# A recurrent scan on TensorE: the turned w leaves out a half block's last step, which VectorE adds, and TensorE sums the rows in PSUM

## What was changed

The w of a block is now turned three times: part 0 when steps 0 to 2 are written, part 1 when steps 0 to 6 are, part 2 with all eight at the start of the next block. The share of the half block's last step, which parts 0 and 1 leave out, is added by VectorE, from an edge of coefficients that TensorE picks out of one row of the stored coefficients (`make_edge`, with a matrix that is zero but for one row) and ScalarE copies. TensorE puts the value rows into the bank with an identity matmul (`start_rows`), adds both states' reads of keys and queries there, and both outputs into another bank; ScalarE copies the base rows of a half block (`copy_base`) and one output instead of two. VectorE makes the prediction with one reduction over four rows: two of the base and two of the correction. The layout of w is by step, then batch. `kq` gets a third part, a copy of the first, so that both states' keys and queries can lie in two orders. The reads of older blocks run with the newest block's coefficients first. The diff, cut to its core; lines that it takes away stand in the kernel above:

```diff
-            cross = [(k, x) for k in range(n) for x in range(2)]
+            cross = [(k, x) for k in reversed(range(n)) for x in range(2)]
             for i, (k, x) in enumerate(cross):
                 steps[i * SPAN // len(cross)].append(("cross", k, x))
-            for i, (k, x) in enumerate(cross[:-2]):
-                steps[i * SPAN // len(cross) + 2].append(("read", k, x))
+            for i, (k, x) in enumerate(cross):
+                if k < n - 1:
+                    steps[min(i * SPAN // len(cross) + 1, BLK - 1)].append(("read", k, x))
...
+            def start_rows(n):
+                if n >= 2:
+                    pe.wait_ge(base_ready, 2 * (n - 2) + 2)
+                return pe.matmul(acc[n % 2][:, 0:3 * P].rearrange("p (c r) -> p c r", c=3), c.ident[:, :],
+                                 v3[:, n, :].unsqueeze(1).broadcast_to([P, 3, P]), start=True, stop=True,
+                                 skip_group_check=True)
+            def read_rows(n, k, x, times):
+                return pe.matmul(accr[n % 2][:, x:x + 2, times, :], s.wt[:, k, x, :], s.cross[:, k, x, 0:2, times, :],
+                                 start=False, stop=True, skip_group_check=True)
+            def read_out(n, k, x):
+                return pe.matmul(outr[n % 2], s.wt[:, k, x, :], s.cross[:, k, x, KIND_O, :, :],
+                                 start=(k == max(0, n - 2) and x == 0), stop=True, skip_group_check=True)
...
+            def turn_w(n, part):
+                pe.wait_ge(w_ready, BLK * n + (HALF - 1, BLK - 1, BLK)[part])
                 for x in range(2):
+                    ins = pe.transpose(wtb[:, x * P:(x + 1) * P], w[:, x, 0, n, :, :].rearrange("p t b -> p (t b)"),
                                        c.ident[:, :])
                 ins.then_inc(wt_ready, 1)
+            def read_near(n):
+                pe.wait_ge(wt_out, turns(n, 0))
+                for x in range(2):
+                    pe.wait_ge(x_out, stored[n, "near", n, x])
+                    ins = pe.matmul(accr[n % 2][:, x:x + 2, SECOND, :], s.wt[:, n, x, :], s.near[:, n % 2, x, 0:2, :, :],
+                                    start=False, stop=True, skip_group_check=True)
+                ins.then_inc(acc_ready, 1)
+            def read_last(n):
+                pe.wait_ge(wt_out, turns(n - 1, 1))
+                for x in range(2):
+                    pe.wait_ge(x_out, stored[n, "cross", n - 1, x])
+                    ins = read_rows(n, n - 1, x, FIRST)
+                ins.then_inc(acc_ready, 1)
+            def read_near_out(n):
+                for x in range(2):
+                    ins = pe.matmul(outr[n % 2][:, SECOND, :], s.wt[:, n, x, :], s.near[:, n % 2, x, KIND_O, :, :],
+                                    start=(n == 0 and x == 0), stop=True, skip_group_check=True)
+                ins.then_inc(o_ready, 1)
+            def read_rest(n):
+                pe.wait_ge(wt_out, turns(n - 1, 2))
+                pe.wait_ge(base_ready, 2 * n + 1)
+                for x in range(2):
+                    read_rows(n, n - 1, x, SECOND)
+                read_near_out(n - 1)
+                if n >= 2:
+                    pe.wait_ge(o_read, n - 1)
+                for x in range(2):
+                    ins = read_out(n, n - 1, x)
+                ins.then_inc(rest_read, 1)
+            def make_edge(n, h):
+                for x in range(2):
+                    for kind in range(2):
+                        i = kind if x == 0 else 1 - kind
+                        if h:
+                            pe.wait_ge(x_out, stored[n, "near", n, x])
+                            src = s.near[:, n % 2, x, i, :, :]
+                        else:
+                            pe.wait_ge(x_out, stored[n, "cross", n - 1, x])
+                            src = s.cross[:, n - 1, x, i, FIRST, :]
+                        at = 2 * P + (2 * x + kind) * HALF * BATCH
+                        ins = pe.matmul(wtb[:, at:at + HALF * BATCH].rearrange("p (t b) -> p t b", b=BATCH), pick[:, h, :], src,
+                                        start=True, stop=True, skip_group_check=True)
+                ins.then_inc(edge_made, 1)
...
+                        if kind == "cross" and 1 <= n < NB - 1 and k < n:
+                            pe.wait_ge(z_ready, n)
...
+                    if t == 0 and n:
+                        turn_w(n - 1, 2)
+                    if t == HALF - 1:
+                        pe.wait_ge(edge_ready, 2 * n + 1)
+                        turn_w(n, 0)
+                    if t == BLK - 1:
+                        if n < NB - 1:
+                            pe.wait_ge(edge_ready, 2 * n + 2)
+                        turn_w(n, 1)
                     pe.wait_ge(sq_ready, T + 1)
                     pe.matmul(errb[:, 0:BATCH], c.ones[:, :], sq[:, :], start=True, stop=True).then_inc(err_ready, 1)
+                    if t == 0:
+                        if n:
+                            read_rest(n)
+                        if n < NB - 1:
+                            start_rows(n + 1)
+                    if t == 1:
+                        if n == 0:
+                            pe.wait_ge(picked, 1)
+                        make_edge(n, 1)
+                    if t == BLK - 2 and n < NB - 1:
+                        make_edge(n + 1, 0)
                     if t == HALF - 1:
+                        read_near(n)
+                    prepare(n, t, ("read", "cross"))
                     if t == BLK - 1 and n < NB - 1:
+                        read_last(n + 1)
+                    prepare(n, t, ("near",))
+                    if t == BLK - 1 and n == NB - 1:
+                        pe.wait_ge(wt_out, turns(n, 1))
+                        read_near_out(n)
...
+            def copy_wt(n, part):
+                act.wait_ge(wt_ready, turns(n, part))
+                if part == 1:
+                    act.wait_ge(acc_ready, 2 * n + 2)
+                if part == 2:
+                    act.wait_ge(acc_ready, 2 * n + 3)
+                act.activation(s.wt[:, n, :, :].rearrange("p x v -> p (x v)"), wtb[:, 0:2 * P], ACT.Copy).then_inc(wt_out, 1)
+            def copy_base(n, h):
+                j = 2 * n + h
+                act.wait_ge(acc_ready, j + 1)
+                if j >= 2:
+                    act.wait_ge(w_ready, HALF * (j - 1))
+                act.activation(rows[:, j % 2, :, :, :], accr[n % 2][:, :, HALF * h:HALF * h + HALF, :], ACT.Copy
+                               ).then_inc(base_ready, 1)
+            def copy_edge(n, h):
+                j = 2 * n + h
+                act.wait_ge(edge_made, j)
+                if j >= 3:
+                    act.wait_ge(w_ready, HALF * (j - 2) + 1)
+                if j >= 3:
+                    act.wait_ge(w_ready, HALF * (j - 2) + 1)
+                if j >= 3:
+                    act.wait_ge(w_ready, HALF * (j - 2) + 1)
+                act.activation(edge[:, j % 2, :, :, :].rearrange("p c t b -> p (c t b)"), wtb[:, 2 * P:4 * P], ACT.Copy
+                               ).then_inc(edge_ready, 1)
+            def copy_outs(n):
+                act.wait_ge(o_ready, n + 1)
+                act.activation(m.out[:, 0, n * P:(n + 1) * P], outb[n % 2][:, 0:P], ACT.Copy, scale=-1.0).then_inc(o_read, 1)
+            copy_base(0, 0)
             for n in range(NB):
                 for t in range(BLK):
+                    if t == 0 and n:
+                        copy_wt(n - 1, 2)
+                    if t == HALF - 1:
+                        copy_wt(n, 0)
+                    if t == BLK - 1:
+                        copy_wt(n, 1)
                     act.wait_ge(err_ready, BLK * n + t + 1)
+                    act.activation(sig4[:, n, t, :], errb[:, 0:BATCH], ACT.Sigmoid, scale=1.0 / (1.0 + 1e-6)
                                    ).then_inc(sig_ready, 1)
+                    if t == 1:
+                        copy_edge(n, 1)
+                    if t == 1 and n:
+                        copy_outs(n - 1)
+                    if t == BLK - 2 and n < NB - 1:
+                        copy_edge(n + 1, 0)
+                    if t == HALF - 1:
+                        copy_base(n, 1)
+                    if t == BLK - 1 and n < NB - 1:
+                        copy_base(n + 1, 0)
+            copy_outs(NB - 1)
...
+            last_rows = c.ident[:, :].rearrange("p (t b) -> p t b", b=BATCH)
+            then(dve.tensor_reduce(own_row[:, 1:2], last_rows[:, HALF - 1, :], AX.X, ALU.add))
+            then(dve.tensor_reduce(own_row[:, 0:1], last_rows[:, BLK - 1, :], AX.X, ALU.add))
+            for h in range(2):
+                done.inc(dve.tensor_scalar(pick[:, h, :], c.ones[:, :], own_row[:, h:h + 1], None, ALU.mult))
+            dve.wait_ge(dve_done, done.n)
+            dve.sem_inc(picked, 1)
             for n in range(NB):
                 work = items(n + 1)
                 for t in range(BLK):
                     T = BLK * n + t
                     h, r = divmod(t, HALF)
```

(115 more changed lines are left out.)

96 lines of the change are left out of this document (19 added, 77 removed).

## The program it belongs to

```python
def step(carry, inp):
    fH, sH, nS = carry
    k_t, v_t, q_t, af_t, as_t, imp_t, pw_t, nu_t = inp
    pred = (einsum('bq,bqv->bv', q_t, fH) + einsum('bq,bqv->bv', q_t, sH)) * 0.5
    err = sum((v_t - pred) ** 2, axis=-1)
    sur_e = sigmoid(err / (1.0 + 1e-6))
    kv = k_t[:, :, None] * v_t[:, None, :]
    fH = af * fH + (1 - af) * sur_e * (kv - k_t[:, :, None] * einsum('bk,bkv->bv', k_t, fH))
    sH = a_s * sH + (1 - a_s) * upd_slow * sur_e * (kv - k_t[:, :, None] * einsum('bk,bkv->bv', k_t, sH))
    nS = nS + (surprise > 0.7) * (nu_t - nS) * 0.1
    out_t = pw_t[0] * (q_t . fH) + pw_t[1] * (q_t . sH) + pw_t[2] * nS
```

## Where the time went without the edit

| what | before |
|---|---|
| time, median of 3 runs (range) | 1482.17 us (1481.8 to 1484.2) |
| the profiled execution: its time, its span | 1477.92 us, 1476.2 us |
| TensorE matmul, busy in the span | 1256.0 us (85%) |
| VectorE, busy in the span | 959.2 us (65%) |
| ScalarE, busy in the span | 644.4 us (44%) |
| the scan, 813 to 1012.6 us: TensorE, VectorE, ScalarE busy | 139.74, 121.27, 23.13 us of 199.60 |

### Profiler output for the unedited kernel

How to read it: one execution, slowest core, us unless ns; L and a number is a source line. 1 busy time by engine, 2 the same in 40 slices (tenths; PEclk the granted TensorE clock), 3 DMA queues, 4 the chain that set the end, 5 groups by cost and what they waited for, 6 DMA issues and landing times. The chain is left out here.

```text
span 1476.2 us, 35759 instructions
## 1 busy us (share of the span) xinstructions
PE 1256.0 (85%) x14366; PEld 842.4 (57%) x14366; DVE 959.2 (65%) x2112; ACT 644.4 (44%) x1316; POOL 185.4 (13%) x228
## 2 busy tenths in 40 slices
PE   3589999999999999998497567781559999999998
PEld 2267777777777777776353334451326565656664
DVE  8466666666666666663866556757556666666665
ACT  3156666665666666666075111010223434344443
POOL 4322222222222222210000000100000000000000
PEclk9799999999999999999698679995569999999999
DMA  4443444334444444320200000000034433333442
GB/s 153 94 124 93 107 111 108 100 104 112 114 104 101 114 113 108 97 58 14 63 1 0 1 0 1 1 1 0 22 86 121 114 114 124 118 111 119 124 114 78
DMA packets 57008, 119.58 MB, mean 81 GB/s; under 512 B 14192, under 2 KB 27760, under 8 KB 56880
## 3 DMA queue, kind: packets, MB, share of 16 engines
q1 hardware_dynamic: 56880, 117.74, 29.1%
HBM read 74.94 MB, written 1.84 MB: 52 GB/s over the span
## 5 line engine op out<-in xcount | busy, mean ns | idle before, releaser
L474 DVE TENSOR_REDUCE mx<-bank 128x1 f32<-128x384 f32 (+1 forms) x512 | 282.8, 569 | 140.0 <-PE bank L601 139.5
L601 PE MATMUL bank<-kT,qblk 96*128 96x384 f16 (+1 forms) x512 | 171.9, 338 | 27.3 <-issue 21.4
L624 PE MATMUL bank<-qblk,kT 98*128 98x128 f16 (+1 forms) x1664 | 178.1, 220 | 9.2 <-ACT weights_room L382 6.8
L289 POOL TENSOR_TENSOR ctx<-rows_room,ctx 128x384 f16<-128x384 f32 (+1 forms) x128 | 121.3, 952 | 420.5 <-DVE ctx L463 413.5
L624 PEld LDWEIGHTS bank<-qblk,kT 98*128 98x128 f16 (+1 forms) x1664 | 125.5, 99 | 60.1 <-ACT qblk L387 9.6
L382 ACT ACTIVATE rows_room<-bank 128x384 f32<-128x384 f32 (+1 forms) x256 | 131.4, 516 | 38.4 <-PE bank L624 38.0
L1774 ACT ACTIVATE hidh<-hid 128x512 f16<-128x512 f32 x96 | 60.4, 629 | 198.1 <-DVE hid L1817 198.1
L382 ACT ACTIVATE weights_room<-bank 128x384 f32<-128x384 f32 (+1 forms) x256 | 129.8, 515 | 36.5 <-PE bank L624 35.7
L587 PE MATMUL bank<-wkvh,ctx 128*128 128x256 f16 (+1 forms) x832 | 144.1, 274 | 0.0
L468 DVE SCALAR_TENSOR_TENSOR kl<-bank,bk_scaled,kh 128x384 f16<-128x384 f32 (+1 forms) x128 | 80.6, 632 | 76.0 <-ACT kh L364 75.4
L581 PE MATMUL bank<-ctx,wkvh 128*128 128x384 f16 (+1 forms) x512 | 110.0, 337 | 9.0 <-POOL ctx L289 8.6
(11 more groups left out here) (279 smaller groups left out, 2066.4 us busy)
## 6 DMA issues: line engine op xcount, KB each, us to landing
rows_room<-in_ctxT_dram SPq DMA_DIRECT2D x32, 800.5 KB, 5.0
kT<-kh SPq DMA_DIRECT2D x256, 100.1 KB, 2.5
cw<-cw_rows SPq DMA_DIRECT2D x192, 128.0 KB, 2.5
kT<-kl SPq DMA_DIRECT2D x128, 100.1 KB, 2.6
wgu<-in_guT_dram SPq DMA_DIRECT2D x48, 256.0 KB, 2.7
wd<-in_downT_dram SPq DMA_DIRECT2D x48, 128.0 KB, 2.6
q_rows<-v SPq DMA_DIRECT2D x48, 32.0 KB, 1.8
ctx<-in_x_dram SPq DMA_DIRECT2D x1, 1024.0 KB, 5.8
```

What stands on the lines that cost most here:

```text
L289: pool.tensor_tensor(ctx_hl[u][1][:, j, c0:c0 + w], raw[:, j, c0:c0 + w], ctx_hl[u][0][:, j, c0:c0 + w], ALU.subtract).then_inc(ctx_low, 1)
L474: dve.tensor_reduce(mx[:, h, p, n:n + 1], score[n % 2][:, 0:COLS[n][1]], AX.X, ALU.max).then_inc(mx_done, 1)
L601: pe.matmul(score[n % 2][:, 0:w], qblk[u][0:STACK, g, :, :].rearrange("p h q -> p (h q)"), kT[u][0:STACK, g, c0:c0 + w], start=True, stop= ...
L624: ins = pe.matmul(keyed[n % 2][0:rows, s * P:(s + 1) * P], kT[u][:, g, m0:m0 + rows], qblk[u][:, g, :, :].rearrange("p h q -> p (h q)"), s ...
```

## Measured

Run time went down by 2.9%.

The kernel with the change takes 1439.05 us (median of 4 runs, 1436.49 to 1440.57) against 1481.99 us before (4 runs); the ratio is 0.9713, 95% interval 0.9693 to 0.9733.

A forecast was written before the change was run, and what follows sets the result against it. The prediction took the scan's serial step loop, with VectorE's waits at half-block crossings, as the bound. Gains of 31, 4 and 1 us against costs of 17 and 5 us made -14 us: 1468 us, range 1457 to 1477.

The forecast's parts named there:

- 14 us forecast: Whole kernel: the summed gain, -31 - 4 - 1 + 17 + 5 = -14 us, giving 1468 us; faster at 0.88.
- About 2.1 us per crossing, 31 us: Scan's 15 half-block crossings: taking the last w out of VectorE's wait frees about 2.1 us each, 31 us.
- left 1 us beside an inner step of 2.07: Crossings: product, copy of about 0.4 us and hand-overs stay, estimated at 1 us more than an inner step.
- this split: TensorE in the scan: reads split in two, counted among added work estimated at 5 us per block.
- About 4 us of loss in each of blocks 4 to 6 and 1 us in each of the others, 17 us: Scan: errors' matmuls queue behind TensorE's added work, mostly in the busy late blocks; 17 us lost.
- the 5 us for VectorE's larger corrections: Scan: VectorE's larger corrections at crossings and its picks before the first step cost about 5 us.
- the 4 us gained in the inner chain: Scan: reading base rows by one copy and dropping one inner-chain add give perhaps 4 us more.
- The added work itself: TensorE per block: eight selection matmuls, a third turn, a 384-column identity matmul and split reads, estimated at 5 us.
- The rule behind the step: Scan: added TensorE work costs little in first blocks with room, but delays errors' matmuls in busy late ones.
- The 1.2 us for the add that falls away after the scan: After the scan: one add of 1.2 us falls away, counted as 1 us gained.

## Looking back

### Why the prediction was wrong

The main cause of the gain is the one forecast: the turn of w left the wait between half blocks. In the kernel before, w was transposed, copied, multiplied and read in series at every crossing into another half block. The 15 crossings took 80.8 us from sigmoid to sigmoid; after the change they take 43.5 us. With the turn alone put back behind the last step, all else as changed, the crossings took 66.9 us, VectorE's wait for its rows rose from 11.6 to 38.1 us, the scan took 18.9 us more and the kernel 1464.15 us instead of 1439.05. So the early turn carries 18.9 of the 30.8 us that the scan lost. Part of the 18.9 may be the clock, which in the first two blocks was lower with the turn late; in the five blocks at full clock (0.99 or more) in both kernels the early turn is worth 9.9 us. The direction was right; the size was not, 14 us forecast and 42.9 us measured (1481.99 to 1439.05 us).

- "About 2.1 us per crossing, 31 us": measured 37.3 us, 2.5 per crossing. The forecast took one crossing of 5.07 us for typical and left 1 us beside an inner step of 2.07; the mean was 5.38 us and became 2.90. The early turn accounts for 23.4 of the 37.3 us. Of the other 13.9, 12.9 lie in the seven crossings into a new block. There TensorE now multiplies for the next four rows only, 0.71 us in the last such crossing with the turn late against 1.56 us before, both at full clock, and does the rest behind the block's first error. The forecast counted this split as a cost only. Its share was read from the traces; no run undid it alone, and the higher clock is in the 13.9 us too. The three reads of PSUM by VectorE (0.37, 0.25 and 0.26 us before), which became one copy by ScalarE, are a small part: with that copy given back to VectorE the scan took 2.4 us more and the kernel 1445.36 us.
- "About 4 us of loss in each of blocks 4 to 6 and 1 us in each of the others, 17 us", the price of TensorE's added work, is the step that failed most. With the 5 us for VectorE's larger corrections and the 4 us gained in the inner chain it makes +18 us; the gaps from sigmoid to sigmoid inside half blocks grew by 6.5 us in all, and in blocks 4, 5 and 6 by -0.8, 0.0 and +2.8 us. The loss that is there lies mainly in one place, behind the first error of blocks 1 to 6: the typical gap went from 1.87 to 3.50 us, 9.7 us in six blocks. TensorE does there the rest of the product, the value rows and two products for the next block, and much of this is work moved out of a crossing and not added: the rest of the product and the outputs take 1.42 us from start to start in block 5. The added work itself was put at 5 us per block; in block 6, at full clock in both traces, TensorE's busy time rose by 1.84 us. Four matmuls for an edge take 1.08 us together, and a read split into 256 and 128 columns takes 0.65 us from start to start where one of 384 took 0.73. The rule behind the step is right in the late blocks: with the matmuls for the edge issued twice, blocks 3 to 6 grew by 1.7 us each for 1.7 to 1.8 us more of busy TensorE, and the kernel took 1451.47 us.
- Not forecast: GpSimd's multiply of the decays. In blocks 2 to 5 of the kernel before it stretched VectorE's adds and squares ahead of an error, and the gaps it fell into took 3.45, 3.99, 4.54 and 5.43 us; the same gaps take 2.38, 2.79, 2.79 and 3.44 us after, 6.0 us less, which hides part of TensorE's loss. With the prediction made by two adds again the last three stay at 2.78, 2.78 and 3.44 us and only the first returns to 3.46. So 1.1 of the 6.0 us comes from the reduction and 4.9 from where the multiply now falls; why it falls there was not tested.
- The inner chain was priced at a part of 4 us. Putting two adds back for the one reduction cost 9.3 us in the scan and 14.0 us by the medians (1453.07 us), with a lower clock in blocks 0 to 2, where 6.3 of the 9.3 us lie. In block 7 an undisturbed inner step took 2.08 us instead of 1.91. The group of the add in the kernel before read 0.29 us in the mean, where its median is 0.225: the mean holds times in which GpSimd stood in its way.
- Not forecast: 3.3 us ahead of the first sigmoid, from a table load that no longer waits and a shorter idle time of VectorE. The 1.2 us for the add that falls away after the scan does not show: from the last sigmoid to the end it is 464.0 us in both traces, and 462.6 to 465.1 in those of the six other kernels, so one trace could not show it.
- Not forecast either: TensorE's granted clock. It was 0.86, 0.88, 0.92 and 0.88 in blocks 2 to 5 before, and 0.99 and 1.00 after. Its worth was tried on the kernel before by filling TensorE's waits with matmuls nobody reads: with the clock at 1.00 in blocks 1 and 7 (and 0.77 in block 0, from 0.61) the kernel took 1470.04 us, 9.8 us less, and its crossings still 74.0 us. That sizes the clock's part and is no strict bound, since the added matmuls can also stand in the way; how much of it the changed kernel got was not separated. The Trainium skill, "TensorE: Matmul & The Clock Gate", section "What's actually happening", says that the default state is throttled and activity releases it. The trace agrees, though not in proportion: half as many of these matmuls left block 7 at 0.57 with TensorE busy 12.90 of 17.48 us, all of them gave 1.00 with 11.38 of 15.25 us busy.

Undoing the early turn, the reduction and ScalarE's copy one at a time costs 18.9, 9.3 and 2.4 us in the scan, 30.6 together, beside the 30.8 us gained. That they meet so closely is chance: the clock differs in each of them, and the moved product, the added TensorE work and GpSimd's multiply were not undone. The medians differ by 42.9 us and the scan with its opening by 34.1. Of the remaining 8.8 us, 3.3 lie ahead of the opening, where the changed kernel's trace has matmuls at a higher clock than its variants with the same code. The other 5.5 us have no line: the profiled execution of the kernel before was 4.1 us below its median and that of the changed kernel 1.5 above.

### What to carry to other kernels

Where a serial loop waits for a product over the newest data, compute it over all but the last piece ahead of time and add that piece on the engine that already holds it; price the gain by the gap in the loop's own rhythm (sigmoid to sigmoid), not by one engine's wait. Where a product stands in that wait, compute there only what the next steps read, and count what is moved behind it as moved and not as added. Price added TensorE work by start-to-start times of such passes at the clock of that stage, since summed durations of pipelined matmuls count their overlap twice: a pass for the edge lasts 0.275 us (median), and eight in a row take 1.08 us. And use a group's median, not its mean, for an operation on the critical chain.

### What the runs showed of the hardware

GpSimd's multiply stretches VectorE's two-input operations that fall into it. In the kernel before, beside one of 3.02 us that began at 928.62, the timeline of VectorE:

```profile
928.64 1.60 DVE L1414 TENSOR_TENSOR res<-res,tmp 128x64 f32<-128x64 f32 x1
930.27 1.41 DVE L1415 TENSOR_TENSOR pred<-res 128x16 f32<-128x16 f32 x1
```

They take 0.225 and 0.175 us elsewhere. In the changed kernel, beside one of 2.07 us that began at 861.88:

```profile
862.13 0.27 DVE L1536 TENSOR_REDUCE pred<-rows 128x16 f32<-128x64 f32 x1
862.43 0.55 DVE L1541 TENSOR_TENSOR sqe<-pred 128x16 f32<-128x16 f32 x1
```

The square took 0.55 instead of 0.17 us, the reduction its usual 0.26; none of its 63 took over 0.268 us. The Trainium skill, "SBUF — State Buffer", section "Who interferes with whom", says that a VectorE instruction with two SBUF inputs contends with a GpSimd instruction that reads SBUF, and that a reduction on trn2 never does; the trace agrees. So the reduction is safe from a stall that the adds are open to. Little of the 9.3 us is owed to that: with the two adds back, one gap in block 2 grew by 1.1 us this way, and the gaps with the longer multiplies of blocks 3 to 5 did not grow. In the changed kernel the longest multiplies fall on the write of w instead, here beside two of 3.58 us together that began at 929.64:

```profile
931.67 1.63 DVE L1566 TENSOR_TENSOR rows_room<-rows,sig 128x64 f32<-128x64 f32 x1 [1.51 <-ACT sig L1458]
```

It takes 0.22 us elsewhere.

TensorE's clock did not follow the added work in proportion. In the kernel before, added matmuls that made TensorE 16.6 us busier in the scan left block 7 at 0.57 and block 1 at 0.79, and twice as many brought both to 1.00 (2.4 GHz), where an inner step of the kernel before fell from 2.07 to 1.87 us.
